# Scores of the first token layer as three fp32r products on 32-row strips, with the order of work laid out anew

## The chip, the cores and the metric

The kernel runs on the 8 cores of one Trainium2 chip. Every core holds 4 of the 32 batch elements and runs the same program; no core talks to another. The metric is the device time of one launch in microseconds, taken on the slowest core.

A core has five engines, each with an instruction queue of its own that is worked in order: TensorE (PE in the profile, with its weight loads listed apart as PEld), VectorE (DVE), ScalarE (ACT), GpSimd (POOL) and SyncE (SP), which only starts DMAs here. They meet at semaphores.

## What is computed

Four cross-attention layers follow one another. Layer 0 attends over the 512 columns of a 128-channel map. Layers 1 to 3 attend over tokens; layer 3 ends in an MLP. The change touches layer 1, whose core is this (NH = 32 query heads, KVH = 8 key heads, 4 query heads to a key head, HD = 16):

```python
q = hidden_state @ Wq + bq
k = encoder_hidden_state @ Wk + bk
v = encoder_hidden_state @ Wv + bv
q = q.reshape(b, l, KVH, GROUPS, HD).transpose(0, 2, 3, 1, 4)
k = k.reshape(b, s, KVH, HD).transpose(0, 2, 1, 3)
scores = jnp.einsum('bkgld,bksd->bkgls', q, k) * scale
attn = jax.nn.softmax(scores + mask, axis=-1)
out = jnp.einsum('bkgls,bksd->bkgld', attn, v)
x = layernorm(out @ Wo + bo + hidden_state) * gamma + beta
```

Here a core has b = 4, and l = s = 128 tokens.

## The kernel before

The 4 batch elements of a core go in two groups of two. Layer and group make a session: sessions 0 and 1 are layer 1, 2 and 3 are layer 2, 4 and 5 are layer 3. Layer 0 comes first and is called session -1. The scores of a session are cut into tiles of 128 rows by 512 columns, one bank of the matmul memory each: 16 tiles to a session of layer 1 and layer 3, 8 in layer 2, 16 for all of layer 0.

**Slots.** All engines walk through the same row of slots, one tile to a slot. For each slot every engine has a fixed list: tile t's scores, maxima and exponentials belong to slot t, its normalisation (`normalise`, POOL, L1312) to slot t+1, its turning (`turn_probs`, PE, L842, four 128x128 transposes) to slot t+3 (TURN). The scores of four tiles are made together (`scores`, L832), and so are their products with the values (`weigh`, L874 in layer 1).

**Jobs.** All other matrix work is a list of jobs. `PLACED` gives each its session and slot: ("q", e, n) and ("k", e, ...) and ("v", e, ...) are pieces of the projections of session e, "x", "c" and "r" turn the inputs, "o" is the output projection. PE makes a job in its slot into one of three banks (`make`, or L72 to L74 where `split_product` records its three matmuls), and ACT or DVE takes it out (`keep`). `KEPT_BY_ACT` says which of the two does it.

**Weights.** Projections are three fp32r matmuls each: high part times high part, high times low, low times high. So each weight piece comes by DMA into `stage`, is rounded to its high part by ACT (L156) or DVE (L158), as `HI_BY_ACT` says, in two cuts of 512 columns, and POOL subtracts to get the low part (L165). `SPLITS` gives the slots, `LO_PACE` how many low parts POOL makes in a slot.

**Scores of layer 1.** Queries stand head by head on partitions: a strip of 32 partitions holds two key heads of 16. `spread_keys` (L217) writes the keys twice with half of each strip zeroed, so that a product over 32 rows sees one key head only. A tile is one key head: four matmuls, one to a query head, of 32 rows, 128 stationary and 128 moving columns in plain fp32. The trace shows each plain fp32 matmul as two records. Four tiles use the four strips, one after another in the order of the instructions. The queries are scaled and biased when they are taken out of the bank (ACT L977, DVE L1105).

What sets the order of the work is this hand-written list and the semaphores; nothing is chosen while the kernel runs.

Of the kernel before, what the change touches and what calls it, by code (L numbers as in the profile page):

```python
# [25 lines left out]
P = 128  # L26
# [144 lines left out]
class Core:  # L171


    def __init__(self, nc, stack, a):
# [12 lines left out]

        self.q0, self.k0 = sb("q0", [P, DC * GP]), sb("k0", [P, 2048])
# [38 lines left out]
    def plan_stream(self):  # L227
# [24 lines left out]
        for name in ("o3", "up0", "up1", "down0", "up2", "down1", "up3", "down2", "down3"):  # L252
# [7 lines left out]
L0_NORMS = {-2: [("stats", 1, 0), ("stats", 1, 1)], -1: [("norm", 1, 0), ("norm", 1, 1), ("stats", 2, 0), ("stats", 2, 1)],  # L260
            3: [("norm_by_dve", 2, 1), ("norm", 2, 0), ("stats", 3, 0)], 4: [("stats", 3, 1)], 6: [("norm_by_dve", 3, 0), ("norm", 3, 1)]}


class Columns:
# [26 lines left out]
    def sources(self, w):  # L291
# [17 lines left out]
PLACED = [(-1, -1, ("Mm", -1, 0)), (-1, -1, ("Mn", -1, 0)), (-1, 1, ("Mm", -1, 1)), (-1, 1, ("Mn", -1, 1)), (-1, 2, ("V", -1, 0)),  # L309
# [50 lines left out]

SPINS = {"fold": 12, "Mm": 0, "Mn": 2, "high": 0}

LATE = set()

RESIDUAL_LEAD = 2

NORMS = {2: ((0, 2), (0, 6), (0, 10)), 3: ((1, 1), (1, 2), (1, 4))}


def at(session, slot):  # L370
# [123 lines left out]
def layers(core, out):  # L494
# [29 lines left out]
    with ExitStack() as stack:  # L524
# [77 lines left out]
        def kv_head(n):  # L602

            return n % 4, n // 4
# [842 lines left out]
```

## Time and profile before

| | us |
|---|---|
| median of 3 runs | 398.19 (398.08 to 398.21) |
| the profiled execution | 401.61 |
| span of its slowest core (core 0), first to last instruction | 399.5 |
| spans of the cores of its die (0 to 3) | 399.0 to 399.5 |
| spans of the other die (4 to 7) | 395.0 to 396.2 |
| PE busy, core 0 | 383.2 |
| POOL, DVE, ACT busy, core 0 | 241.4, 261.9, 229.8 |

In the rows of a profile, busy is the time in which at least one instruction of an engine was under way. PE's instructions overlap, so the time from one start to the next says what one costs. Idle time in square brackets is the gap on that engine ahead of the instruction, and what it waited for.

### The profile page before, as it was taken

The numbers are of one execution on the slowest core, as the hardware profiler recorded it, in microseconds if no ns is written. First come the engines' busy times: TensorE is split into PE (matmuls) and PEld (weight loads), VectorE is DVE, ScalarE is ACT, GpSimd is POOL, SyncE is SP. The second block draws the span as 40 slices with busy tenths as digits, with TensorE's granted clock in tenths as the row PEclk, the third lists the DMA queues.
The fourth block names the chain that finished last, engine by engine and source line by source line (L and its number), as shares of the span: only waits on it lengthen the run. The fifth ranks groups of instructions, "written<-read, shape, count | busy, mean of one in ns | idle before, by whom it ended". The sixth has DMA issues, their size and how long they took to land.

```text
span 399.5 us, 9187 instructions; the slowest of 8 cores (395.0 to 399.5 us)
## 1 busy us (share of the span) xinstructions
PE 383.2 (96%) x3192; PEld 323.0 (81%) x3192; DVE 261.9 (66%) x1029; ACT 229.8 (58%) x762; POOL 241.4 (60%) x221
## 2 busy tenths in 40 slices
PE   7899999799998998999999999989999999999996
PEld 6566797598887997798898889978779998888885
DVE  4878638997989688656434744776882799951302
ACT  2687619989888967759436657677572531201100
POOL 2496965979875539878314429787776955850000
PEclk9999989999999999999999999999999999899999
DMA  7814354121401001533301001120212032400002
GB/s 196 258 9 132 106 137 129 68 94 54 160 2 54 2 2 54 183 109 108 105 2 53 2 2 54 60 100 3 81 54 97 9 107 105 159 0 0 2 0 105
DMA packets 9661, 29.57 MB, mean 74 GB/s; under 512 B 1168, under 2 KB 1552, under 8 KB 9616
## 3 DMA queue, kind: packets, MB, share of 16 engines
q1 hardware_dynamic: 9472, 28.97, 22.6%
q8 instruction: 26, 0.43, 0.4%
q14 instruction: 19, 0.16, 0.1%
q10 hardware_dynamic: 144, 0.02, 0.1%
HBM read 27.94 MB, written 1.05 MB: 73 GB/s over the span
## 4 chain that ended last, share of the span: by engine, by line
PE 80%; POOL 6%; DVE 5%; issue 4%; ACT 3%; DVEq 0%; ACTq 0%; POOLq 0%
PE t_mm L72 15%; PE t_mm L74 14%; PE t_mm L73 14%; PE t_mm L842 9%; PE t_sc L832 4%; PE t_o L852 3%; POOL t_probs L1312 3%; PE t_sc L72 3%; PE t_sc L74 3%; PE t_sc L73 3%; POOL w_lo L165 3%; PE t_o L886 3%; PE t_mm L772 2%; ACT t_probs L1011 2%; DVE t_masked L1155 1%
## 5 line engine op out<-in xcount | busy, mean ns | idle before, releaser
L1312 POOL TENSOR_TENSOR t_probs<-t_probs,t_recip 128x512 f32<-128x512 f32 x96 | 103.3, 1081 | 62.2 <-DVE t_recip L1162 61.6
L165 POOL TENSOR_TENSOR w_lo<-stage,w_hi 128x512 fp32r<-128x512 f32 x74 | 100.7, 1383 | 26.1 <-DVE w_hi L158 19.4
L1011 ACT ACTIVATE t_probs<-t_masked,t_neg_max 128x128 f32<-128x128 f32 (+1 forms) x256 | 106.4, 423 | 6.6 <-DVE t_neg_max L1155 4.2
L1155 DVE CUSTOM_DVE_ANT_0 t_masked<-t_sc,mask 128x128 f32<-128x128 f32 (+1 forms) x256 | 67.2, 319 | 7.8 <-issue 7.7
L72 PE MATMUL t_mm<-turned_hi,w_hi 128*128 128x256 f32 x232 | 68.7, 296 | 0.7 <-DVE turned_lo L1100 0.7
L74 PE MATMUL t_mm<-turned_hi,w_lo 128*128 128x256 f32 x232 | 65.9, 284 | 0.0
L73 PE MATMUL t_mm<-turned_lo,w_hi 128*128 128x256 f32 x232 | 65.9, 284 | 0.0
L842 PE MATMUL t_mm<-identity,t_probs 128*128 128x128 f32 x384 | 58.8, 279 | 6.7 <-POOL t_probs L1312 5.2
L842 PEld LDWEIGHTS t_mm<-identity,t_probs 128*128 128x128 f32 x384 | 43.3, 141 | 20.3 <-POOL t_probs L1312 11.4
L995 ACT ACTIVATE t_probsT<-t_mm 128x512 f32<-128x512 f32 x62 | 36.9, 596 | 33.2 <-PE t_mm L842 32.2
L1011 ACT ACTIVATION_READ_ACCUMULATOR t_probs<-t_masked,t_neg_max 128x1 f32 x256 | 50.0, 195 | 0.0
L72 PEld LDWEIGHTS t_mm<-turned_hi,w_hi 128*128 128x128 f32 x232 | 44.7, 193 | 2.6 <-issue 1.1
L73 PEld LDWEIGHTS t_mm<-turned_lo,w_hi 128*128 128x128 f32 x232 | 44.8, 193 | 0.4 <-issue 0.2
L74 PEld LDWEIGHTS t_mm<-turned_hi,w_lo 128*128 128x128 f32 x232 | 44.7, 193 | 0.0
L158 DVE CAST w_hi<-stage 128x512 fp32r<-128x512 f32 x40 | 33.4, 886 | 1.2 <-PE t_mm L74 0.6
L1169 DVE COPY t_probsT<-t_mm 128x512 f32<-128x512 f32 x34 | 23.0, 676 | 16.3 <-PE t_mm L842 15.9
L453 ACT ACTIVATE t_h<-t_sc,cols 128x256 f32<-128x256 f32 (+1 forms) x16 | 9.2, 575 | 34.7 <-PE t_sc L74 34.7
L72 PE MATMUL t_mm<-w_hi,turned_hi 128*128 128x512 f32 (+1 forms) x64 | 24.2, 378 | 0.0
L1100 DVE TENSOR_TENSOR turned_lo<-t_mm,turned_hi 128x512 fp32r<-128x512 f32 x20 | 13.5, 688 | 14.9 <-ACT turned_hi L973 14.7
L74 PE MATMUL t_mm<-w_hi,turned_lo 128*128 128x512 f32 (+1 forms) x64 | 23.3, 363 | 0.0
L73 PE MATMUL t_mm<-w_lo,turned_hi 128*128 128x512 f32 (+1 forms) x64 | 23.2, 362 | 0.0
L72 PE MATMUL t_sc<-turned_hi,w_hi 128*128 128x256 f32 (+1 forms) x64 | 22.5, 351 | 0.0
(165 smaller groups left out, 805.5 us busy)
## 6 DMA issues: line engine op xcount, KB each, us to landing
stage<-in_weights SPq DMA_DIRECT2D x37, 512.0 KB, 3.7
stage<-in_ctxT SPq DMA_DIRECT2D x4, 512.0 KB, 4.5
l_c_sb<-in_ctx SPq DMA_DIRECT2D x4, 256.0 KB, 6.6
x_cur<-in_x SPq DMA_DIRECT2D x4, 256.0 KB, 6.5
t_r<-in_ctx SPq DMA_DIRECT2D x2, 512.0 KB, 7.8
t_rows<-in_rows SPq DMA_DIRECT2D x1, 832.0 KB, 7.7
t_rows<-in_rows SPq DMA_DIRECT2D x1, 768.0 KB, 4.5
out<-t_probsT SPq DMA_DIRECT2D x3, 256.0 KB, 2.0
```

What stands on the lines that cost most here:

```text
L72: pe.matmul(out, w_hi, m_hi, start=first, stop=False)
L73: pe.matmul(out, w_hi, m_lo, start=False, stop=False)
L74: return pe.matmul(out, w_lo, m_hi, start=False, stop=last)
L158: engine.tensor_copy(hi, source(self.stage(n))).then_inc(self.hi_done[0], 1)
L165: pool.tensor_tensor(lo, source(self.stage(n)), as_f32(hi), ALU.subtract).then_inc(self.lo_done, 1)
L832: last = pe.matmul(scored_to, w, m, start=True, stop=True)
L842: last = pe.transpose(mm[k][:, n * P:(n + 1) * P], probs[:, t % RING, n * P:(n + 1) * P], identity[:, :])
L995: act.activation(probsT[:, t % TURNED, :], mm[k][:, :], ACT.Copy).then_inc(mm_kept[k], 1)
L1011: last = act.activation(probs[:, t % RING, cols], masked[:, t % RING, cols], ACT.Exp, scale=-1.0, bias=neg_max[:, t % RING, n:n + 1], accu ...
L1155: last = dve.tensor_tensor_reduce(out=masked[:, t % RING, cols], in0=sc[t % TOGETHER][:, cols], in1=mask, scale=-1.0, scalar=-MASKED, op0= ...
L1169: dve.tensor_copy(probsT[:, t % TURNED, :], mm[k][:, :]).then_inc(mm_kept[k], 1)
L1312: pool.tensor_tensor(p, p, recip[:, t % RING, 0:H].unsqueeze(2).to_broadcast([P, H, BANK // H]), ALU.mult).then_inc(scaled, 1)
```

## The change

**Scores.** In layer 1 a tile is now a pair of query heads against a pair of key heads: two matmul groups of 128 stationary and 256 moving columns on one strip. The moving operand is the block diagonal that `spread_keys` already makes. The queries and the spread keys are each split into a high and a low fp32r part, and each product is three fp32r matmuls that add up in the bank: q_hi·k_hi, q_hi·k_lo, q_lo·k_hi. For four tiles that is 24 matmuls in place of 16 of plain fp32 (32 records).

**What the split needs.** ACT rounds each of the eight query jobs to its high part and DVE makes the low part; before, each job was taken out by one of the two. Of a key job, DVE writes the spread keys to a new tile `k1_whole`, ACT rounds it (128x512), POOL subtracts. PE waits for POOL (`k1_split`) ahead of a session's first scores. POOL's subtraction stands at the head of the key job's slot, ahead of that slot's normalisation. The scale 1/4 moves from the queries into the mask of halves that spreads the keys.

**Weighing.** The products with the values become 8 matmuls of 256 moving columns in place of 16 of 128, still plain fp32; the rows of Wo are laid out to match by the host.

**Order.** `PLACED`, `SPLITS`, `LO_PACE`, `TURNED_BY_ACT`, `KEPT_BY_ACT`, `WEIGHED_AT`, `HI_BY_ACT`, `AHEAD`, `LATE`, `CLEARED_AT`, `L0_NORMS` and `NORMS` are all new. Most entries move by a slot or two. Six weight pieces go from ACT to DVE for their rounding (ctx 5, k2 0, o3 0, o3 1, up0 0, v2 1) and six from DVE to ACT (kv1 0, q1 1, k3 1, v3 0, up0 1, down0 1). The order of the loads on SP stays.

```diff
-CLEARED_AT = (0, 5)
+CLEARED_AT = (-1, 4)
-LO_PACE = [(1, 3), (4, 2), (4, 4), (1, 2), (2, 4), (1, 0), (1, 4)]
+LO_PACE = [(1, 4), (4, 2), (7, 4), (1, 2), (0, 6), (1, 0), (3, 5)]
-          ... (0, 6, ("q", 1, 0)), (0, 9, ("q", 1, 1)), (0, 9, ("k", 1, 0)), ... (0, 12, ("q", 1, 2)), (0, 12, ("q", 1, 3)),
+          ... (0, 9, ("q", 1, 1)), (0, 6, ("q", 1, 0)), (0, 7, ("k", 1, 0)), ... (0, 7, ("q", 1, 2)), (0, 12, ("q", 1, 3)),
-SPLITS = ... (0, 4, ("k2", 0), None), (0, 8, ("k2", 1), None), ...
+SPLITS = ... (0, 6, ("k2", 0), None), (0, 8, ("k2", 1), None), ...
 scores(first):
+                if layer == 1:
+                    if first == FIRST[e]:
+                        pe.wait_ge(k1_split, e + 1)
+                    (q_hi, q_lo), (k_hi, k_lo) = split_queries(e), split_keys(e)
+                    for h in range(2):
+                        for q, k in ((q_hi, k_hi), (q_hi, k_lo), (q_lo, k_hi)):
+                            for t in range(first, first + TOGETHER):
+                                strip, pair = strip_pair(tile(t)[4])
+                                own = slice(32 * strip, 32 * (strip + 1))
+                                to = sc[t % TOGETHER][:, h * 2 * P:(h + 1) * 2 * P].rearrange("p (o k) -> p o k", o=2)
+                                last = pe.matmul(to, q[own, 2 * pair + h, tokens], k[own, :, tokens], start=k is k_hi and q is q_hi, stop=q is q_lo)
+                                if h == 1 and q is q_lo:
+                                    last.then_inc(scored, 1)
+                    return
-                        if layer == 1:
-                            strip, half = kv_head(n)
-                            w, m = queries(e)[own, h, tokens], keys(e)[own, half, tokens]
 weigh(first):
-                        for h in range(4):
-                            last = pe.matmul(o_ps[h * 32:(h + 1) * 32, strip * P:(strip + 1) * P], values(e)[:, b, 0, g * 32:(g + 1) * 32],
-                                             probsT[:, t % TURNED, h * P:(h + 1) * P], start=n == 0, stop=half == 1, skip_group_check=True)
+                    for half in range(2):
+                        for t in range(first, first + TOGETHER):
...
+                            last = pe.matmul(to, values(e)[:, b, 0, g * 32:(g + 1) * 32], turned, start=half == 0, stop=half == 1, skip_group_check=True)
 ACT, keep(job):
+                if kind == "q" and layer == 1:
+                    act.wait_ge(mm_done, jobs.done(job))
+                    act.activation(split_queries(e)[0][:, job[2], :], mm[k][:, 0:GP], ACT.Identity, bias=core.col("q1", job[2])).then_inc(hi_done, 1)
+                elif kind == "k" and layer == 1:
+                    jobs.wait_kept(act, mm_kept, [job])
+                    act.activation(k1_sb[e][0][:, :], k1_whole[:, :], ACT.Copy).then_inc(k1_hi_done, 1)
 DVE, keep(job):
+                elif kind == "q" and layer == 1:
+                    hi, lo = split_queries(e)
+                    dve.wait_ge(hi_done, rounded.index(job) + 1)
+                    dve.scalar_tensor_tensor(lo[:, job[2], :], mm[k][:, 0:GP], core.col("q1", job[2]), as_f32(hi[:, job[2], :]),
+                                             ALU.add, ALU.subtract).then_inc(mm_kept[k], 1)
-                    core.spread_keys(dve, k_sb[e % 2], mm[k]).then_inc(mm_kept[k], 1)
+                    at_least(dve, k1_split, e)
+                    core.spread_keys(dve, k1_whole, mm[k]).then_inc(mm_kept[k], 1)
 POOL, at the head of a slot, ahead of normalise(t):
+                for job in keeps.get(s, []):
+                    if job[0] == "k" and job[1] < G:
+                        pool.wait_ge(k1_hi_done, job[1] + 1)
+                        hi, lo = k1_sb[job[1]]
+                        pool.tensor_tensor(lo[:, :], k1_whole[:, :], as_f32(hi[:, :]), ALU.subtract).then_inc(k1_split, 1)
```

## Rows read from the trace of the kernel before

**Rows 1.** The page: busy time, share of the span, instructions.

```profile
PE 383.2 (96%) x3192; PEld 323.0 (81%) x3192; DVE 261.9 (66%) x1029; ACT 229.8 (58%) x762; POOL 241.4 (60%) x221
```

**Rows 2.** Busy time by stretch, core 0: window, length, each engine, clock, DMA.

```profile
58.60:98.80 40.20, 36.28 (x401) 30.67 (x400) 32.73 (x195) 37.09 (x148) 32.22 (x30) 0.99 0.28 88
98.80:140.00 41.20, 39.52 (x471) 34.68 (x471) 35.61 (x194) 36.39 (x149) 25.93 (x24) 1.00 0.16 53
140.00:248.00 108.00, 105.74 (x1015) 93.45 (x1014) 63.36 (x310) 69.82 (x250) 62.98 (x56) 1.00 0.18 62
248.00:300.00 52.00, 50.35 (x519) 41.35 (x518) 38.08 (x160) 35.80 (x110) 40.79 (x38) 1.00 0.17 57
300.00:399.50 99.50, 96.42 (x524) 82.36 (x522) 52.65 (x69) 18.66 (x36) 40.84 (x30) 0.96 0.17 59
```

**Rows 3.** The same view of core 4, the last stretch.

```profile
300.00:399.50 99.50, 91.85 (x508) 77.99 (x506) 52.86 (x69) 17.74 (x35) 39.03 (x29) 1.00 0.17 59
```

**Rows 4.** The chain that ended last: start, time, what; layer 1, then later.

```profile
58.63 1.33 PE t_sc L832 x32
...
72.69 0.63 ACT w_hi L156
...
73.39 1.30 POOL w_lo L165
...
93.89 0.59 ACT t_probsT L995
...
131.91 1.10 PE t_sc L832 x32
...
248.38 1.08 PE t_sc L832 x16
```

**Rows 5.** The same chain: a product with 512 moving columns in plain fp32.

```profile
25.28 3.43 PE t_o L852 x8
```

**Rows 6.** PE and ACT in order of time: start, time, line, operation.

```profile
57.40 1.24 PE L722 MATMUL t_mm<-l_WolT,l_c_sb 128*128 128x128 f32 x8
...
111.61 0.28 PE L73 MATMUL t_mm<-turned_lo,w_hi 128*128 128x256 f32 x1
...
112.80 0.28 PE L74 MATMUL t_mm<-turned_hi,w_lo 128*128 128x256 f32 x1
...
92.85 1.15 ACT L156 ACTIVATE w_hi<-stage 128x512 fp32r<-128x512 f32 x2
```

**Rows 7.** Waits between 50 and 142: who, for whom, total, times, longest.

```profile
PE t_mm L842 <- POOL t_probs L1312: 2.4, 5, 0.9
```

**Rows 8.** Single lines: engine, operation, count, ns min/median/max.

```profile
L977 ACT ACTIVATE t_q<-t_mm,cols x2: 463/469/475, 77.8 to 92.5; 128x256 f32<-128x256 f32 x2
L1105 DVE TENSOR_SCALAR q<-t_mm,cols x4: 483/483/483, 52.3 to 57.6; 128x256 f32<-128x256 f32 x4
L158 DVE CAST w_hi<-stage x40: 409/519/1558, 23.4 to 355.9; 128x512 fp32r<-128x512 f32 x40
L165 POOL TENSOR_TENSOR w_lo<-stage,w_hi x74: 1264/1318/1746, 25.1 to 358.6; 128x512 fp32r<-128x512 f32 x74
```

**Rows 9.** DVE by line and shape, 46 to 142: busy, mean ns.

```profile
L158 DVE CAST w_hi<-stage 128x512 fp32r<-128x512 f32 x5 | 3.1, 654 | 0.0
L217 DVE SCALAR_TENSOR_TENSOR t_k<-t_mm,cols,own_half 128x512 f32<-128x512 f32 x1 | 0.8, 750 | 0.5 <-PE t_mm L74 0.5
```

**Rows 10.** DVE and POOL in order of time.

```profile
76.76 1.64 DVE L1243 SCALAR_TENSOR_TENSOR t_r<-t_r,t_c_rstd 128x512 f32<-128x512 f32 x1
...
87.38 0.75 DVE L1243 SCALAR_TENSOR_TENSOR t_r<-t_r,t_c_rstd 128x512 f32<-128x512 f32 x1
```

**Rows 11.** POOL in order of time, and PE's turnings of the tiles it frees.

```profile
76.12 1.74 POOL L165 TENSOR_TENSOR w_lo<-stage,w_hi 128x512 fp32r<-128x512 f32 x1
...
80.56 1.04 POOL L1312 TENSOR_TENSOR t_probs<-t_probs,t_recip 128x512 f32<-128x512 f32 x1 [0.26 <-DVE t_recip L1162]
...
83.72 0.60 PE L842 MATMUL t_mm<-identity,t_probs 128*128 128x128 f32 x4
```

More of the change, by code:

```diff
@@ L185, in __init__ @@
         self.warm = sb("warm", [P, 1])
+        with ExitStack() as first:
+            own = lambda name, width: first.enter_context(nc.sbuf_tensor(name, [P, width], F32R))
+            q1_hi, k1_hi, k1_lo, q1_lo = own("q1_hi0", DC * GP), own("k1_hi0", 2 * GP), own("k1_lo0", 2 * GP), own("q1_lo0", DC * GP)
+            self.q1, self.k1 = (q1_hi, q1_lo), (k1_hi, k1_lo)
         self.q0, self.k0 = sb("q0", [P, DC * GP]), sb("k0", [P, 2048])
@@ L504, in layers @@
     jobs = Jobs(sorted(placed, key=lambda placed: (placed[0], 1 if placed[1][0] == "t" else 0 if placed[1] in AHEAD else 2)), 3)
-    rounded = [job for job in jobs.names if job[0] in ("x", "c", "r", "Mn", "Mm")]
+    rounded = [job for job in jobs.names if job[0] in ("x", "c", "r", "Mn", "Mm") or job[0] == "q" and job[1] < G]
     keeps = {}
@@ L538, in layers @@
             own = lambda name, shape: attention.enter_context(nc.sbuf_tensor(f"t_{name}", shape, F32))
+            with ExitStack() as first:
+                split = lambda name, width: first.enter_context(nc.sbuf_tensor(name, [P, width], F32R))
+                q1_hi, k1_hi, k1_lo, q1_lo = split("q1_hi1", DC * GP), split("k1_hi1", 2 * GP), split("k1_lo1", 2 * GP), split("q1_lo1", DC * GP)
+            q1_sb, k1_sb = [core.q1, (q1_hi, q1_lo)], [core.k1, (k1_hi, k1_lo)]
             q_sb = [core.q0, own("q1", [P, DC * GP])]
@@ L633, in queries, with split_queries, split_keys @@
             return core.q1_view(q_sb[e % 2])
+        def split_queries(e):
+            return [core.q1_view(part) for part in q1_sb[e]]
+        def split_keys(e):
+            return [core.k1_view(part) for part in k1_sb[e]]
         def keys(e):
             layer = SESSIONS[e][0]
-            if layer == 1:
-                return core.k1_view(k_sb[e % 2])
             if layer == 2:
@@ L868, in weigh @@
                 if layer == 1:
[L869 to L875 removed]
+                    for half in range(2):
+                        for t in range(first, first + TOGETHER):
+                            strip, pair = strip_pair(tile(t)[4])
+                            g = 2 * strip + half
+                            turned = probsT[:, t % TURNED, :].rearrange("p (h o q) -> p h o q", h=2, o=2)[:, :, half, :]
+                            to = o_ps[strip * 32:(strip + 1) * 32, pair * 2 * P:(pair + 1) * 2 * P].rearrange("p (h q) -> p h q", h=2)
+                            last = pe.matmul(to, values(e)[:, b, 0, g * 32:(g + 1) * 32], turned, start=half == 0, stop=half == 1, skip_group_check=True)
                 else:
@@ L975, in keep @@
                     act.wait_ge(mm_done, jobs.done(job))
-                    if kind == "q" and layer == 1:
-                        last = act.activation(queries(e)[:, job[2], :], mm[k][:, 0:GP], ACT.Identity, bias=core.col("q1", job[2]), scale=Q_SCALE[1])
-                    elif kind == "q":
+                    if kind == "q":
                         last = act.activation(queries(e)[:, job[2], :], mm[k][:, 0:GP], ACT.Identity,
@@ L1019, in _ @@
             act.wait_ge(core.cols_loaded, 16)
[L1021 to L1023 removed]
+            at_col, width = COLS["q3"]
+            act.mul(core.cols[:, at_col:at_col + width], core.cols[:, at_col:at_col + width], Q_SCALE[3]).then_inc(l0.aux_ready, 1)
             act.activation(core.col("gate"), core.col("gate"), ACT.Tanh).then_inc(l0.aux_ready, 1)
[L1026 removed]
+            act.wait_ge(l0.aux_ready, 2)
             for s in range(-L0_TILES - 2, SLOTS):
```

67 lines of the change are left out of this document (29 added, 38 removed), and 56 rows, old and new, of tables (PLACED, SPLITS).

## The prediction

> **What bounds the kernel now.** I read the page's busy times first: PE is at work 96% of the span, no other engine over 66% [rows 1]. That is an average, so I then took the busy times by stretch. From 140 on PE alone is full: 105.7 of 108.0 us, then 50.4 of 52.0, with 69.8 us or less on any other engine in the first of these [rows 2]. In layer 1, from 58.6 to 140, it is not alone. In the first half ACT has 37.1 of 40.2 us, PE 36.3, DVE 32.7, POOL 32.2; in the second PE has 39.5 of 41.2, ACT 36.4, DVE 35.6 [rows 2]. So the stage that the change edits has three engines near their end at once, and a microsecond taken from PE there need not be a microsecond of the kernel. The chain that ended last confirms it: it passes from PE to ACT and POOL at 72.69, to ACT at 93.89, and between these back to PE [rows 4].
>
> The profiled execution took 401.61 us around a span of 399.5; the median of the runs is 398.19. Part of the 3.4 us between them is the clock of core 0's die: in the last 99.5 us core 0 was granted 0.96 of full speed and PE was busy 96.4 us, core 4 had 1.00 and 91.9 [rows 2, 3]. The change leaves that stretch's matrix work alone, so I work out a difference in the profiled execution and take it off the median.
>
> **The scores themselves.** Layer 1 has eight groups of four tiles. A group is 32 records and holds the chain for 1.10 us, 1.33 where the kernel enters layer 1 [rows 4]. Each strip gets 8 of the 32, so a record costs its strip 1.10 / 8 = 0.138 us. A plain fp32 record of 512 columns alone costs 3.43 / 8 = 0.429 us [rows 5], or 0.107 for 128 columns. The four strips do run side by side, and a strip adds 0.030 us to each record. In layer 3 the same line has 16 records of 256 columns in 1.08 us [rows 4]: 0.270 each against 0.214 alone, 0.056 more.
>
> After the change a strip gets 6 records of 256 columns in fp32r. Such a record costs 0.119 us on the full array: ten starts from 111.61 to 112.80 [rows 6]. No row shows fp32r on a strip. At the bare rate a group takes 6 x 0.119 = 0.71 us; with 0.030 more per record, 0.89; with 0.056 more, 1.05. I take 0.89, as the 0.030 is from the very line and strips that are replaced. That is 0.21 us less for a group, between 0.05 and 0.39. Five of the eight groups lie on the chain (58.63 the first, 131.91 the last, [rows 4]); the other three stand beside ACT and POOL work. So 5 x 0.21 = **1.05 us off**, from 0.25 to 1.95; if all eight counted, 0.4 to 3.1.
>
> The weighing has the same columns in half the instructions. The pair of score rows above says what that is worth: 32 records of 128 columns 1.10 us, 16 of 256 columns 1.08 [rows 4]. I put it at nothing, with 0.02 us a group as its bound. PE's work in the same slots covers it either way.
>
> **What the split adds.** In session 1, ACT rounds four query jobs at 0.47 us where it took out two, and the 512-column keys once, at about 0.58 (half of the 1.15 us of two weight cuts). DVE makes four low parts at about 0.48 where it took out two. POOL subtracts once, about 1.32 [rows 6, 8]. Session 0 has four roundings and its keys more, but they fall in front of 58.6, where ACT's queue is short. In exchange two weight pieces of layer 2 (k2 0 and v2 1, four cuts) go from ACT's queue to DVE's. For the first half of layer 1 that gives:
>
> ACT 37.1 + 2 x 0.47 + 0.58 - 2 x 1.15 = 36.3 us. DVE 32.7 + 2 x 0.48 + 4 x 0.65 = 36.3 us, with 0.65 as the mean of the casts of this part of the kernel [rows 9]. PE 36.3 - 4 x 0.21 = 35.5 us. POOL 32.2 + 1.3 = 33.5 us.
>
> The fullest engine falls from 37.1 to 36.3. The place where this shows is 93.89: there the chain runs on ACT, and the two cuts of v2 1, 1.15 us from 92.85, stand directly ahead of it [rows 4, 6]. They go, and the rounding of a query job may come in. I take **0.6 us off**, from 0 to 1.15.
>
> **Waits that it adds.** (a) POOL must subtract the keys of session 1 at the head of slot 7, ahead of normalising tile 6. POOL waits there for ACT, which first has the exponentials of tile 7 to do; behind it in POOL's queue stand that normalisation and the low parts of k2 0, and PE waits for the normalisation to turn the tile. In the trace tile 6 is normalised by 81.60 and turned at 83.72 [rows 11], so 2.1 us of cover. I put the delay at up to one key subtraction and its wait, 1.8 us, so the cover just holds; without the cover it would cost the full 1.8. (b) On the other side, a pile on POOL goes: at 72.69 the chain waits for ACT's rounding of k2 0 and POOL's low part [rows 4], and in all PE loses 2.4 us in this stretch waiting for POOL's normalisations [rows 7]. k2 0 moves two slots back and the clearing of the value pads one slot forward. So (a) and (b) together lie between 2.4 off and 1.8 on; I take **0.2 off**, near the middle, since the same POOL work still has to pass in the same slots. (c) Entering layer 1, the last query job now passes ACT and then DVE, 0.47 + 0.48 in place of 0.48 [rows 8]. The value job of layer 0 (1.24 us on PE, from 57.40, [rows 6]) stands ahead of the scores and covers 0.95 but hardly the hand-over as well: **0.1 on**, 0.5 if the cover fails. The keys' three steps, 0.75 + 0.58 + 1.32 us [rows 6, 8, 9], are covered by the four query jobs behind them, 48 matmuls of 0.119.
>
> **The rest of the order.** Past 140, PE is idle 2.3 + 1.6 us up to 300 [rows 2]; a new order can win at most that, and it can as well open a gap. I have no row that says which: nothing, from 1.0 off to 1.5 on. SP's loads keep their order, and the six roundings moved each way cancel in number.
>
> **Sum.** -1.05 - 0.6 - 0.2 + 0.1 = -1.75. The profiled execution would take 399.9, the median **396.4 us**.
>
> **A rule against the change.** Four casts go to an engine that has a neighbour. The trace shows what that does: DVE's multiply-add over layer 2's context takes 0.75 us at 87.38, and 1.64 at 76.76, while POOL's subtraction beside it takes 1.74 in place of the usual 1.32 [rows 8, 10, 11]. The casts run from 0.41 to 1.56 [rows 8]. The Trainium skill, "SBUF — State Buffer", section "Who interferes with whom", says that DVE and POOL share a port pair that one instruction holds to its end, that a cast in DVE's two-port mode contends for it, and that ACT waits for no one. The long ends of these rows agree. By that rule a rounding moved from ACT to DVE costs more than the lane time, on both engines; this is the second rival.
>
> **Rivals.** (1) More comes through: the strips run at the bare rate, 0.71 us, and the new order lets all eight groups count. 8 x 0.39 = 3.1, with 0.1 of the rest: 395.0 us. For it: PE is the fullest engine over the whole span [rows 1]. Against it: ACT's and POOL's pieces of the chain.
>
> (2) Slower: DVE becomes the bound of layer 1's first half. It decides from the point where DVE's 33.7 us without the casts, plus four casts, passes ACT's present 37.1: a mean of 0.85 us. At the longest cast, 1.56, DVE would have 39.9 us [rows 2, 8], 2.8 more than the fullest engine now. Against that stand the chain's two score groups of the second half, 0.4. That is +2.4 at its end, +1.6 where I would put it: 399.8 us. For it: the new POOL subtraction is one more neighbour. Against it: the mean in this part is 0.65 [rows 9].
>
> (3) The saving is covered: ACT, DVE and POOL set layer 1's pace, the shorter groups only lengthen PE's waits, and the hand-overs eat the relief: 398.1 us. For it: the 5.6 us that PE is idle in layer 1 already [rows 2].
>
> (4) The change doesn't do what it says: fp32r on strips does not run side by side. 24 x 0.119 = 2.86 us a group, 1.76 more, five or eight times: 407 to 412 us. Against it: the fp32 records on the same strips do overlap [rows 4, 5].
>
> **How the numbers follow.** The forecast has 0.40, (1) 0.18, (2) 0.17, (3) 0.21, (4) 0.04. A measurement of this kernel tells 0.2%, 0.8 us, from no change. Faster: 0.40 + 0.18 = 0.58. Same: 0.21. Slower: 0.21. The range leaves out (4) and the tails of (1) and (2): it goes from 394.2 to 400.0, the forecast's own from 395.3 to 397.4.
>
> **What would show it.** Right, step by step: score groups of 24 records in about 0.9 us; ACT and DVE about even in layer 1's first half; the four moved casts near 0.65; at the first scores a gap of 0.1 on PE. Wrong: groups near 2.9 us; casts above 0.85 with DVE full; PE waiting for POOL around slot 9 of session 0 for more than the 2.4 us it loses now; or PE's idle time past 140 grown by a microsecond or more, which would mean that the new order and not the scores set the result.

## The result, and the profile after

The changed kernel takes **410.98 us** (410.05 to 413.06, 6 runs) against 398.24 (398.08 to 399.38, 6 runs) of the kernel before on the same chip: ratio **1.0324, 95% interval 1.0295 to 1.0353**. I had forecast 396.4. In some executions the cores of a die hold a lower granted clock for long stretches, and the time is 10 us or more longer: these are left out of what follows, which leaves two executions each of e9 and e10 and, of e2, whose median with them is 427.2, four cores of the profiled one. The time is lost on every core alike: the spans are 406.5 to 408.5 us. The page of the slowest one, its span, its busy times and the clock in 40 slices (compare [rows 1]):

```profile
span 408.5 us, 8809 instructions; the slowest of 8 cores (406.5 to 408.5 us)
...
PE 383.2 (94%) x3000; PEld 317.3 (78%) x3000; DVE 269.9 (66%) x1025; ACT 236.9 (58%) x776; POOL 244.4 (60%) x223
...
PEclk9999999999898999989999999999999999999999
```

PE has 192 instructions less and no shorter busy time (383.2 on core 0 of the kernel before, 378.9 on its core 4, where the clock was 1.00). The clock's digits below 9 stand for the slices from 102, 123 and 174 us, in layer 1's second half and layer 2's first session, so I cut the span by stages. Busy time by stretch, from the first scores of a stage to those of the next (entry, session 0, session 1, session 2, sessions 3 and 4 together; the rest is not shown), first core 4 of the kernel before, then core 6 of the changed one (columns as in [rows 2]):

```profile
0.00:57.04 57.04, 53.72 (x273) 39.48 (x273) 39.52 (x105) 32.01 (x71) 38.64 (x46) 1.00 0.51 146
57.04:97.09 40.05, 36.04 (x402) 30.44 (x401) 32.77 (x195) 37.13 (x148) 32.23 (x30) 1.00 0.28 87
97.09:143.20 46.11, 44.45 (x506) 39.16 (x505) 38.90 (x208) 38.16 (x156) 28.21 (x27) 1.00 0.14 47
143.20:173.64 30.44, 28.18 (x289) 24.75 (x288) 21.28 (x105) 22.98 (x91) 23.55 (x21) 1.00 0.34 110
173.64:260.82 87.18, 86.97 (x829) 77.13 (x829) 48.23 (x225) 52.55 (x174) 48.91 (x43) 1.00 0.16 55
```

```profile
0.00:59.20 59.20, 54.58 (x272) 39.47 (x273) 39.15 (x102) 36.45 (x80) 38.70 (x47) 1.00 0.49 142
59.20:100.71 41.51, 36.36 (x336) 28.86 (x336) 36.35 (x196) 36.48 (x147) 33.33 (x30) 1.00 0.25 82
100.71:150.00 49.29, 44.78 (x398) 37.09 (x397) 41.85 (x211) 36.98 (x153) 30.38 (x28) 0.93 0.14 44
150.00:187.15 37.15, 31.27 (x270) 26.49 (x269) 24.10 (x105) 25.43 (x97) 26.11 (x24) 0.95 0.26 93
187.15:274.87 87.72, 86.78 (x830) 77.28 (x829) 49.86 (x226) 51.19 (x171) 47.94 (x43) 1.00 0.16 55
```

The lengths in the second column tell where the time went: +2.2 up to the first scores, +1.5, +3.2, +6.7 and +0.5; what follows is 0.6 shorter. So nearly three quarters of the loss are in sessions 1 and 2, where the clock of this core is below 1.00 as well. The score groups themselves came out as costed; the chain that ended last has four of them (some records are missing from the trace; compare [rows 4]):

```profile
59.20 1.01 PE t_sc L846 x23
...
80.25 0.91 PE t_sc L846 x19
...
114.55 0.92 PE t_sc L846 x20
...
138.76 0.91 PE t_sc L846 x19
```

The waits of PE name the new losses (total, times, longest); in layer 1 before, the longest for POOL was 0.9 us [rows 7]:

```profile
PE t_mm L869 <- POOL t_probs L1348: 8.4, 10, 2.0
PE t_mm L790 <- DVE x_cur L1253: 4.0, 1, 4.0
PE t_mm L869 <- DVE t_probsT L1203: 2.5, 1, 2.5
```

The longest wait of each line is one stop. In order of time (start, duration), L1251 and L1253 being DVE's two multiply-adds of a normalised output, L1348 POOL's normalisation of a tile, L165 a low part:

```profile
102.85 1.04 POOL L1348 TENSOR_TENSOR t_probs<-t_probs,t_recip 128x512 f32<-128x512 f32 x1
102.88 1.56 DVE L1251 SCALAR_TENSOR_TENSOR x_cur<-x_cur,t_mv,t_rows 128x512 f32<-128x512 f32 x1
103.85 3.44 POOL L165 TENSOR_TENSOR w_lo<-stage,w_hi 128x512 fp32r<-128x512 f32 x2
104.47 1.69 DVE L1253 SCALAR_TENSOR_TENSOR x_cur<-x_cur,t_rstd,t_rows 128x512 f32<-128x512 f32 x1
...
108.68 0.52 PE L869 MATMUL t_mm<-identity,t_probs 128*128 128x128 f32 x3 [2.53 <-DVE t_probsT L1203]
...
125.83 2.99 POOL L165 TENSOR_TENSOR w_lo<-stage,w_hi 128x512 fp32r<-128x512 f32 x2
...
128.79 2.48 POOL L1348 TENSOR_TENSOR t_probs<-t_probs,t_recip 128x512 f32<-128x512 f32 x2
130.33 0.94 PE L869 MATMUL t_mm<-identity,t_probs 128*128 128x128 f32 x4 [1.98 <-POOL t_probs L1348]
...
169.24 2.54 POOL L165 TENSOR_TENSOR w_lo<-stage,w_hi 128x512 fp32r<-128x512 f32 x2
169.34 3.98 DVE L1251 SCALAR_TENSOR_TENSOR x_cur<-x_cur,t_mv,t_rows 128x512 f32<-128x512 f32 x1
171.72 1.05 POOL L1348 TENSOR_TENSOR t_probs<-t_probs,t_recip 128x512 f32<-128x512 f32 x1
173.36 0.75 DVE L1253 SCALAR_TENSOR_TENSOR x_cur<-x_cur,t_rstd,t_rows 128x512 f32<-128x512 f32 x1
174.16 0.66 PE L790 MATMUL t_mm<-identity,x_cur 128*128 128x128 f32 x4 [4.03 <-DVE x_cur L1253]
```

At 103 and at 169 a DVE instruction that takes 0.72 us where POOL is idle (e5, below) starts just after one of POOL's and ends 0.55 us behind POOL: at 103 behind one normalisation, at 169 behind two low parts and a normalisation, 3.98 us. The one at 104.47 ends 0.55 us behind the first of two low parts, which ends at 105.6. At 126 two low parts, themselves lengthened, stand in POOL's queue ahead of the normalisation for which PE waits. Behind each stop the granted clock of this core falls to about half, 1.2 in place of 2.4 GHz. The view by stretches again, windows behind the three stops:

```profile
110.00:114.00 4.00, 4.00 (x13) 3.05 (x12) 2.43 (x16) 3.49 (x17) 2.67 (x3) 0.57 0.15 52
...
130.00:134.00 4.00, 3.67 (x25) 2.07 (x26) 3.32 (x26) 3.05 (x14) 2.31 (x3) 0.57 0.42 131
...
174.00:176.00 2.00, 1.84 (x8) 1.61 (x9) 1.22 (x3) 1.14 (x3) 0.00 (x0) 0.73 0.00 0
176.00:178.00 2.00, 2.00 (x6) 1.52 (x6) 0.18 (x1) 0.49 (x1) 1.95 (x2) 0.50 0.66 211
178.00:180.00 2.00, 2.00 (x14) 1.71 (x13) 0.79 (x3) 0.79 (x2) 0.68 (x2) 0.91 0.95 385
```

Missing clock times length is 4 x 0.43 = 1.7 us behind the first and the second, 0.54 + 1.00 + 0.18 = 1.7 behind the third. The three stops of this core are 2.5 + 2.0 + 4.0 = 8.5 us, with the clock 13.7. That is about the whole loss, but it doesn't yet say what caused it: the order, the split, or both.

The other cores have the same three stops to within 0.03 us, but not the same falls of the clock. It fell behind the stop of 4.0 us on all eight cores, behind that of 2.5 on six and behind that of 2.0 on two; on three cores it fell near 74 too, behind two stops of 1.0 and 1.1 us. Core 4, first window:

```profile
110.00:114.00 4.00, 4.00 (x47) 3.15 (x49) 3.59 (x19) 4.00 (x20) 2.87 (x4) 1.00 0.03 7
```

So a stop does not always bring the slow stretch; each fall costs about 1.7 us where it comes.

### The profile page after: what moved, and what is told of

The parts are those of the page before. It is cut to its first block, busy times and chain, and to the rows that moved or that the text cites. A ratio compares the mean times of both kernels' runs of the same rounds, so it can differ in the third digit from the quotient of the medians.

```text
span 408.5 us, 8809 instructions; the slowest of 8 cores (406.5 to 408.5 us)
## 1 busy us (share of the span) xinstructions
PE 383.2 (94%) x3000; PEld 317.3 (78%) x3000; DVE 269.9 (66%) x1025; ACT 236.9 (58%) x776; POOL 244.4 (60%) x223
## 3 DMA queue, kind: packets, MB, share of 16 engines
HBM read 27.94 MB, written 1.05 MB: 71 GB/s over the span
## 4 chain that ended last, share of the span: by engine, by line
PE 68%; POOL 11%; DVE 9%; issue 6%; ACT 3%; DMA 1%; DVEq 0%; ACTq 0%; POOLq 0%
PE t_mm L72 13%; PE t_mm L74 13%; PE t_mm L73 13%; PE t_mm L869 7%; POOL w_lo L165 5%; POOL t_probs L1348 5%; PE t_sc L72 3%; PE t_sc L73 3%; PE t_sc L74 3%; PE t_o L913 2%; PE t_sc L859 2%; ACT t_probs L1042 2%; PE t_o L879 2%; PE t_mm L790 2%; DVE x_cur L1251 2%
## 5 line engine op out<-in xcount | busy, mean ns | idle before, releaser
L1348 POOL TENSOR_TENSOR t_probs<-t_probs,t_recip 128x512 f32<-128x512 f32 x96 | 103.4, 1084 | 75.5 <-DVE t_recip L1196 75.4
L165 POOL TENSOR_TENSOR w_lo<-stage,w_hi 128x512 fp32r<-128x512 f32 x74 | 101.0, 1388 | 22.7 <-DVE w_hi L158 16.2
L1026 ACT ACTIVATE t_probsT<-t_mm 128x512 f32<-128x512 f32 x68 | 40.3, 592 | 27.8 <-PE t_mm L869 27.5
L1042 ACT ACTIVATION_READ_ACCUMULATOR t_probs<-t_masked,t_neg_max 128x1 f32 x256 | 48.9, 191 | 0.0
L1203 DVE COPY t_probsT<-t_mm 128x512 f32<-128x512 f32 x28 | 18.8, 672 | 12.8 <-PE t_mm L869 12.8
L72 PE MATMUL t_mm<-w_hi,turned_hi 128*128 128x512 f32 (+1 forms) x64 | 25.6, 400 | 0.0
L74 PE MATMUL t_mm<-w_hi,turned_lo 128*128 128x512 f32 (+1 forms) x64 | 24.7, 386 | 0.0
L73 PE MATMUL t_mm<-w_lo,turned_hi 128*128 128x512 f32 (+1 forms) x64 | 24.3, 380 | 0.0
L1196 DVE RECIPROCAL t_recip<-t_total 128x4 f32<-128x4 f32 (+2 forms) x96 | 15.8, 165 | 10.9 <-ACT t_probs L1042 9.9
```

The source lines that it names most:

```text
L72: pe.matmul(out, w_hi, m_hi, start=first, stop=False)
L73: pe.matmul(out, w_hi, m_lo, start=False, stop=False)
L74: return pe.matmul(out, w_lo, m_hi, start=False, stop=last)
L165: pool.tensor_tensor(lo, source(self.stage(n)), as_f32(hi), ALU.subtract).then_inc(self.lo_done, 1)
L1026: act.activation(probsT[:, t % TURNED, :], mm[k][:, :], ACT.Copy).then_inc(mm_kept[k], 1)
L1042: last = act.activation(probs[:, t % RING, cols], masked[:, t % RING, cols], ACT.Exp, scale=-1.0, bias=neg_max[:, t % RING, n:n + 1], accu ...
```

## The experiments

The theory at the start (P) was that only the new order of work is at fault. The rival (S) was that the split's extra steps are. Times are medians; ratios are to the kernel before on the same chip.

| run | us | ratio, 95% interval |
|---|---|---|
| e1 new scores, old order | 412.09 | 1.0347 (1.0329 to 1.0364) |
| e2 old scores, new order | see text | see text |
| e3 no low parts beside a root | 405.54 | 1.0183 (1.0166 to 1.0200) |
| e4 PE fed in two of the stops | 408.68 | 1.0266 (1.0251 to 1.0282) |
| e5 POOL waits for the multiply-adds | 408.03 | 1.0235 (1.0220 to 1.0250) |
| e6 e3 and e5 | 404.72 | 1.0154 (1.0136 to 1.0172) |
| e7 e1, queries split by DVE alone | 407.79 | 1.0226 (1.0209 to 1.0243) |
| e8 e7, keys by DVE too | 405.25 | 1.0161 (1.0144 to 1.0178) |
| e9 e7, keys subtracted 2 slots later | 402.3 | two executions |
| e10 e1 without the split | 400.1 | two executions |
| e11 e9, keys 4 slots later, scaling later | 400.91 | 1.0072 (1.0059 to 1.0086) |
| e12 e10, scaling later | 397.69 | 0.9989 (0.9980 to 0.9998) |
| e13 e6, scaling later, layer 1 paced | 400.47 | 1.0069 (1.0049 to 1.0088) |
| e14 e13, sessions 2 and 4 paced | 401.37 | 1.0068 (1.0056 to 1.0080) |
| e15 e13, session 4 paced | 400.56 | 1.0037 (1.0025 to 1.0049) |
| e16 e15 without POOL's waits | 403.51 | 1.0127 (1.0113 to 1.0142) |
| e17 e15, session 0 slower | 412.70 | 1.0343 (1.0323 to 1.0362) |
| e18 before with POOL's waits | 398.87 | 0.9999 (0.9988 to 1.0009) |

**Order or scores (e1, e2).** e1 puts all the tables of before back and keeps the new scores, split and weighing; e2 is the reverse.

```diff
 e1, against the changed kernel (and so for every table of the order)
-LO_PACE = [(1, 4), (4, 2), (7, 4), (1, 2), (0, 6), (1, 0), (3, 5)]
+LO_PACE = [(1, 3), (4, 2), (4, 4), (1, 2), (2, 4), (1, 0), (1, 4)]
```

> The new scores, their splits and the new weighing, on the order of work of the kernel before (all tables as before; the two query jobs of session 1 that ACT alone took out are now taken out as the split wants). Theory P: the 12.7 us come from the new order, which lets POOL and DVE meet in layers 1 and 2 and stops PE three times (2.7, 2.0 and 4.0 us), each stop followed by some 3.4 us at 1.2 GHz. Then this kernel has none of the stops and stands at 396 to 398.5 us. Rival S: the split's own instructions on ACT, DVE and POOL cost the time, in whatever order. Then 405 to 411 us.

> The plain fp32 scores, splits and weighing of the kernel before, on the new order of work (all tables new). Theory P: the stops of PE come with the order: 405 to 412 us. Rival S: without the split's instructions the order costs nothing: 397 to 400 us.

Both are slow, so P alone falls. In e2 the four cores with a granted clock of 0.99 have spans of 405.8 to 407.5 us, 10 to 12 above before's 395 to 396, with stops of 4.0 and 2.3 us in the changed kernel's places. So the order alone stops PE. In e1 the order is the old one and other stops appear. The losses do not add up: each edit alone costs about as much as both together. The timeline of the keys' split there:

```profile
91.08 0.75 DVE L221 SCALAR_TENSOR_TENSOR t_k_whole<-t_mm,cols,own_half 128x512 f32<-128x512 f32 x1 [0.36 <-PE t_mm L74]
91.86 0.63 ACT L998 ACTIVATE k_hi<-t_k_whole 128x512 fp32r<-128x512 f32 x1 [1.73 <-DVE t_k_whole L221]
92.57 1.27 POOL L1402 TENSOR_TENSOR k_lo<-t_k_whole,k_hi 128x512 fp32r<-128x512 f32 x1 [3.06 <-ACT k_hi L998]
93.80 1.49 POOL L1345 TENSOR_TENSOR t_probs<-t_probs,t_recip 128x512 f32<-128x512 f32 x1
...
95.34 0.66 PE L866 MATMUL t_mm<-identity,t_probs 128*128 128x128 f32 x4 [2.63 <-POOL t_probs L1345]
```

POOL stands idle 3.06 us at the head of its slot, waiting for ACT, and the normalisation behind it comes 2.6 us too late for PE. It is wait (a) of the prediction, with its cover gone.

**What the stops cost (e3 to e6).** e3 keeps low parts out of the slots that hold a root for an output of layer 1; e5 makes POOL wait there until DVE is done; e6 has both; e4 puts 8 and 16 matmuls that nobody reads into the second and third stop.

```diff
 e5, POOL, invert_root(u)
+                if u < G * G:
+                    pool.wait_ge(result, normed_units.index(u) + 1)
 e3, POOL, per slot
+                if any(u < G * G for u in outs_at(s)):
+                    count = 0
```

> The changed kernel, but POOL makes no low part of a weight in the four slots in which it inverts the root for an output of layer 1; they come one slot later, behind that slot's normalisation. Theory P: two of the three stops hang on these low parts (2.96 us of them ahead of the normalisation that PE waits for near 129, and 2.5 us beside DVE's multiply-add that takes 3.98 us near 169). The stop of 4.0 us shrinks to 1.5 or less and the one of 2.0 goes, with the slow clock behind them: 403 to 406 us. Rival S, or the stops have another cause: 409.5 to 412 us.

> The changed kernel, with matmuls that nobody reads put on PE ahead of two of its stops: 8 of 128 columns in plain fp32 before the turning of tile 21, 16 before the turning of the second input of session 3 (some 0.21 us each, 1.7 and 3.4 us). They fill time in which PE would stand still. If the clock that falls to 1.2 GHz behind each stop costs 1.7 us each time, the two stretches behind run at 2.4 GHz and the kernel gains 2.5 to 3.5 us: 407.5 to 408.5 us. If the slow clock costs nothing, because other engines set the pace there: 410.5 to 411.5 us.

> The changed kernel with one wait more on POOL: behind the root for an output of layer 1, POOL starts nothing until DVE has finished both multiply-adds of that normalisation. Theory (DVE's multiply-adds stand in the way of, and behind, POOL's low parts on shared memory ports): the multiply-adds take about 0.75 us each in place of 1.5 to 4.0, the stops of PE at 106 and at 170 shrink by 1.5 to 3 us each, and the time is 403 to 406 us against 411. Rival (the multiply-adds are late for another reason, and POOL's wait only delays POOL): their durations hardly fall, 409 to 413 us.

> The changed kernel with POOL's wait behind the roots of layer 1 and, besides, without low parts in the slots that hold such a root. Theory (three stops in the order, each from POOL's low parts): all three stops go, 401 to 404 us, less than either edit alone. Rival (the low parts held back only move to another slot and stop PE there): no less than 405 us.

In e3 the third stop falls from 4.0 to 1.5 us, the second is gone, and the first stays at 2.5 (e16, below, shows what is left beside it): 5.4 us back. In e4 the clock stays at 1.00 behind the two fed stops on all eight cores (it had fallen on two and on all eight), and 2.3 us come back though nothing that PE waits for was touched; two times 1.7 was the most it could be. So the clock is a cost of its own. In e5 all eight multiply-adds take 0.72 to 0.75 us, and the first and third stop shrink to 0.8, but the waiting POOL then does two low parts before a normalisation, and PE stops 3.0 us at 132: moved, not removed, and 408.0 is 2 above what I expected. e6 has no stop over 1.8 us, yet on six cores of the profiled execution the clock still falls once, on five behind stops of 0.8 and 1.5 us at 107 and 109; 404.7 is 0.7 above what I expected.

**The hand-overs of the split (e7 to e9).** In the old order: both query parts by DVE (e7); the keys by DVE too (e8); or, on top of e7, POOL's subtraction of the keys behind the normalisation, two slots later (e9).

```diff
 e9, against e7, POOL (session 0's keys stay at the head of the slot; low_keys is the wait for ACT and the subtraction)
                 for job in keeps.get(s, []):
-                    if job[0] == "k" and job[1] < G:
...
+                    if job[0] == "k" and job[1] == 0:
+                        low_keys(job)
                 for t in tile_at(s, 1):
                     normalise(t)
+                for job in keeps.get(s - 2, []):
+                    if job[0] == "k" and job[1] == 1:
+                        low_keys(job)
```

> The new scores in the order of before, with both parts of the queries made by DVE: no hand-over from ACT to DVE. Theory (the hand-overs of the split stop PE in the old order, first those of the queries at 56, then that of the keys at 86 to 98): the stop at 56 goes, that at 86 to 98 stays, 404 to 409 us against 412. Rival (the queries' hand-over costs nothing; DVE's four more operations do): 412 us or more.

> The new scores in the order of before, with all parts of the split, queries and keys, made by DVE alone: no hand-over at all. Theory (hand-overs are the whole cost of the split in the old order): 396 to 400 us, and the time under slow clock in layer 1 goes. Rival (DVE, with about 37 us of work in the 40 us of layer 1's first half, becomes the engine that PE waits for): 400 to 405 us.

> The new scores in the order of before with both parts of the queries made by DVE, as in the run with 407.8 us, and one thing moved: POOL subtracts the keys of session 1 two slots later and behind that slot's normalisation, so POOL no longer waits for ACT ahead of a normalisation. Theory (the subtraction at the head of its slot is what stopped PE 2.5 us at 90.7 and cost it the clock behind that): the stop and the slow stretch behind it go, 4 to 7 us, 401 to 404 us. Rival (the normalisation is late because the softmax of that tile is late, whatever POOL does first): over 406 us.

The queries' hand-over was worth 4.3 us (412.1 to 407.8; 4.8 by the ratios). Moving the subtraction gave about 5 more: e9 took 401.97 and 402.69. The theory held in both. In e8 no hand-over is left and no stop in layer 1 is over 1.2 us, but the rival held (405.25, just over its range). On core 1, whose clock stays at 1.00, DVE is busy 19.43 of the 20 us from 80 to 100, and session 0 takes 42.96 us against 40.05 before. With the long stops gone, DVE became the bound.

**What the scores alone are worth (e10 to e12).** e10 leaves the split out: all three products use the rounded parts, so the steps on ACT, DVE and POOL are those of before. e12 also moves a step that I had not costed, the one-off scaling of the mask of halves, from slot 2 of layer 0 to slot 8. e11 is the full kernel with that move, and the keys four slots later.

```diff
 e11 and e12, DVE
                 if s + L0_TILES == 2:
...
+                if s + L0_TILES == 8:
                     dve.tensor_scalar(core.own_half[:, :], core.own_half[:, :], Q_SCALE[1], None, ALU.mult).then_inc(l0.masks_made, 1)
```

> The new scores and the new weighing in the order of before, without the split: queries and keys are rounded once, each by the engine that took them out before, and all three products use the rounded parts. The low parts of both, and so the last bits of the scores, are left out. This is what the shorter score groups are worth by themselves. Theory of the prediction (five groups on the chain, 0.21 us each): 396.5 to 397.6 us. More comes through (all eight and the entry): 394.5 to 396.5. Covered by ACT, DVE and POOL (rival 3): 397.8 to 398.8 us.

> The scores and the weighing of the change in the order of before, without the split (low parts of queries and keys left out, as in the run with 400.1 us), and with the one-off scaling of the mask of halves in slot 8 of layer 0 in place of slot 2. Theory (the scaling is what kept the shorter scores from showing): 0.7 to 1.0 us less than that run, 399.0 to 399.4, which is before plus the entry's scatter. Rival (the scaling is hidden, and the shorter groups are covered by ACT, DVE and POOL): 400.0 us as it was.

> The new scores in the order of before, queries split by DVE, the keys of session 1 subtracted four slots later (two in the run with 402.0 us), and the one-off scaling of the mask of halves moved from layer 0's slot 2 to its slot 8. Theory (that scaling, 0.93 us on DVE at 18.6 ahead of a tile's maxima, stops PE 0.8 us at 22; the subtraction still stops it 0.8 us at 97): both stops go, 400.2 to 401.2 us, and no version of this change in this order gets below before, since the split's work itself fills DVE and ACT in layer 1's first half. Rival (the remaining loss is only these two stops, the split's work hides): 398.5 to 400.0 us.

e10 took 400.05 and 400.15 us, above before (398.24 and 398.30 beside it), and outside all three ranges. Its timeline shows why: a scaling of two columns, beside a normalisation on POOL from 19.20, takes 0.93 us, the maxima behind it start at 20.30 and a reciprocal behind these at 20.91, and PE stops for the tile that POOL normalises with it. The first fence is e10, the second e12's scaling in slot 8:

```profile
19.34 0.93 DVE L1329 TENSOR_SCALAR own_half<-own_half 128x2 f32<-128x2 f32 x1
...
20.30 0.69 DVE L1098 TENSOR_REDUCE t_neg_max<-t_sc 128x1 f32<-128x512 f32 x1
20.91 0.15 DVE L1188 RECIPROCAL t_recip<-t_total 128x1 f32<-128x1 f32 x1
...
22.46 1.11 PE L864 MATMUL t_mm<-identity,t_probs 128*128 128x128 f32 x4 [0.81 <-POOL t_probs L1340]
```

```profile
33.16 0.15 DVE L1331 TENSOR_SCALAR own_half<-own_half 128x2 f32<-128x2 f32 x1
```

With the scaling moved, e12 takes 397.69: 2.4 us less, some three times what I expected of it. The first scores start at 57.6 on the mean of the cores in place of 59.2, 1.6 of the 2.4; e10's slowest cores, at 397.7 and 398.0, are ones with a mean clock of 0.996 (it fell behind 20 us), others at 1.000 take 395.6 to 396.7. And here at last the shorter scores show in the whole time, 0.1% below before; the first scores of layer 1 to those of layer 2 take 85.4 us in e10 and in e12 alike. Session 0 of e12 on core 4:

```profile
57.54:97.09 39.55, 35.13 (x337) 28.76 (x337) 32.43 (x195) 36.99 (x148) 32.24 (x30) 1.00 0.28 86
```

PE's busy time falls by 0.9 us, from 36.04, but the stage by 0.5: ACT still has 37.0 of it. The full kernel e11, with the scaling moved and the keys four slots later, stands 3.2 us above e12. That is what the split costs with no stop over 1.1 us left in layer 1: its first scores start 1.1 us later (58.65 on the mean of the cores), session 0 takes 40.96 us on core 4, and on three cores, the slowest, the clock falls once behind the stops near 73.

**The new order without its stops (e13 to e17).** e13 adds to e6 the later scaling and a pace of one low part to a slot in layer 1. The others change the pace further; e16 takes POOL's waits out again.

```diff
 e13, e14, e15 (e16 as e15), e17
-LO_PACE = [(1, 4), (4, 2), (7, 4), (1, 2), (0, 6), (1, 0), (3, 5)]
+LO_PACE = [(1, 1), (1, 1), (7, 4), (1, 2), (0, 6), (1, 0), (3, 5)]
+LO_PACE = [(1, 1), (1, 1), (2, 3), (1, 2), (2, 2), (1, 0), (3, 5)]
+LO_PACE = [(1, 1), (1, 1), (7, 4), (1, 2), (2, 2), (1, 0), (3, 5)]
+LO_PACE = [(0, 1), (2, 2), (7, 4), (1, 2), (2, 2), (1, 0), (3, 5)]
```

> The changed kernel with both edits against collisions (POOL waits behind the roots of layer 1; no low parts in those slots), the scaling of the mask of halves in slot 8, and POOL's pace in layer 1 at one low part to a slot in place of up to four. Theory (what is left in the new order is low parts ahead of normalisations, 1.0 to 1.5 us at 97, 110, 131 and 160, and the scaling): 400 to 403 us against 404.7. Rival (the low parts are only late elsewhere, and layer 2's projections wait for them): 404 us or more.

> The paced new order (400.5 us) with POOL's pace of low parts cut down behind layer 1 as well: at most three to a slot in session 2 and two in session 4, in place of seven and six. Theory (what is left there are piles of low parts: 2.6 us ahead of a normalisation at 156, where PE waits 1.4 us; four in a row, 5.2 us, beside DVE's statistics at 260, which take 2.65 us, where PE waits 0.7 to 1.8 us): both stops shrink, 398.5 to 399.7 us. Rival (spread out, the low parts of layer 2's later weights come too late for PE): 400.5 us or more.

> The paced new order with the pace of session 4 alone cut to two a slot; session 2 stays at up to seven. Theory: the stop at 261 goes, that at 156 stays, 399.2 to 400.2 us. Rival (the low parts of session 4 only meet DVE elsewhere): 400.5 us.

> The kernel with session 4 paced, without POOL's waits behind the roots of layer 1: no low parts in those slots, one to a slot elsewhere in layer 1, so little is left on POOL for DVE's multiply-adds to meet. Theory (the pile was the trouble, not POOL's freedom to go on): within 0.5 us of the run with the waits, a little less where POOL's normalisation starts earlier. Rival (POOL's normalisation itself, 1.04 us, holds DVE's multiply-adds up): 0.5 to 1.5 us more than with the waits.

> The paced kernel with session 4 paced (ratio 1.0037) and low parts in every other slot of session 0 only, up to two a slot in session 1. In the paced kernel POOL is busy nearly without a gap from 82 to 103 us, low part and normalisation in turn, and PE waits 1.0 us for a normalisation at 97. Theory (that stretch of POOL is what is left of the loss in layer 1): the stop at 97 goes, 399.5 us or less, level with before or below. Rival (the low parts then crowd session 1, or the split's work on ACT and DVE is what holds layer 1): 400.5 us or more.

Pacing and the later scaling together gave some 4 us (e13), pacing session 4 perhaps a little more (the intervals touch; ratio 1.0037 in e15, the best kernel that computes the whole), pacing session 2 took it back (e14): PE then waits 1.0 us for a low part at 177. A pace of at most two low parts to a slot in both sessions was laid out twice, with POOL's waits and without, and gave no time: PE waits in it without end for a low part. e17 shows the other wall: with low parts of session 0 put off, PE stands still for 10.6 us up to 118.1. The profile names no releaser; a low part that POOL comes to only then ends about that moment (POOL makes two from 116.76 on), so that cause is likely and not shown. e16 is the cleanest test of the collision. First e16, then e15, the same place:

```profile
103.76 1.04 POOL L1349 TENSOR_TENSOR t_probs<-t_probs,t_recip 128x512 f32<-128x512 f32 x1
103.78 1.57 DVE L1251 SCALAR_TENSOR_TENSOR x_cur<-x_cur,t_mv,t_rows 128x512 f32<-128x512 f32 x1
...
105.39 1.69 DVE L1253 SCALAR_TENSOR_TENSOR x_cur<-x_cur,t_rstd,t_rows 128x512 f32<-128x512 f32 x1
...
109.59 0.63 PE L869 MATMUL t_mm<-identity,t_probs 128*128 128x128 f32 x4 [2.53 <-DVE t_probsT L1203]
```

```profile
103.91 0.75 DVE L1251 SCALAR_TENSOR_TENSOR x_cur<-x_cur,t_mv,t_rows 128x512 f32<-128x512 f32 x1
104.69 0.75 DVE L1253 SCALAR_TENSOR_TENSOR x_cur<-x_cur,t_rstd,t_rows 128x512 f32<-128x512 f32 x1
...
107.97 0.63 PE L869 MATMUL t_mm<-identity,t_probs 128*128 128x128 f32 x4 [0.78 <-DVE t_probsT L1203]
```

Two instructions grow from 1.50 to 3.26 us, and PE's stop from 0.78 to 2.53: the whole growth goes through. The stop is 2.5 us on all eight cores; the clock fell behind it on three of them, and not on the one shown. I expected the waits to be needless here; without them the ratio is 0.9 points higher.

**The same wait in the kernel before (e18).** The edit is e5's.

> The kernel before with POOL's wait behind the roots of layer 1, nothing else. There DVE's second multiply-adds take 0.75 to 1.41 us, but PE's longest stop in layer 1 is 1.0 us. Theory (a collision costs what PE waits for, and no PE stop of the kernel before stands behind these): 397.8 to 398.8 us, no change. Rival (the collisions cost in any order): 396 to 397.5 us, faster than before.

The second multiply-adds, up to 1.41 us before, fall there to 0.75 us too, and the time stays (0.9999). A collision costs what PE waits for behind it. No version that computes the whole came below the kernel before.

## Why the prediction was wrong

**The scores**, 1.05 off: the size of a group was right, 0.89 forecast, 0.91 to 1.01 found, so the strips do run side by side and rival (4) is out; that 411 lies in its range of 407 to 412 is chance. The make-up of the group was another than costed: on core 6 the rounds of four strips start 0.12 us apart (80.40, 80.52, 80.64, 80.76, 80.88), which is the bare rate, and what is over is 0.2 us at the start and the end of a group, not 0.03 to each record. The term was mis-sized all the same. From the first scores to the end of session 1, e12 takes 39.55 + 45.87 = 85.42 us against 40.05 + 46.11 = 86.16: 0.74 for eight groups, and 0.45 in the median. I counted five groups because five lay on the chain, but the shorter groups lengthened PE's waits, as rival (3) has it: in session 0 0.5 of PE's 0.9 us came through and the wait for normalisations grew by 0.4; in session 1 0.24 of 0.75, and the wait for DVE's turned tiles grew by 0.6. Nothing in these runs speaks for a cost of the new weighing.

**The balance of session 0**, 0.6 off: the busy times came out as forecast, ACT and DVE 36.5 and 36.35 in the changed kernel, 36.3 forecast, DVE's by luck. The four moved casts took 0.42 to 1.51 us, 1.01 in the mean, where I had 0.65 and had named 0.85 as a sign of being wrong; the statistics of an output, about 1.1 us, had left the stage. First k2 0, then v2 1:

```profile
L158 DVE CAST w_hi<-stage x2: 415/760/1105, 78.4 to 79.4; 128x512 fp32r<-128x512 f32 x2
...
L158 DVE CAST w_hi<-stage x2: 1006/1256/1507, 95.5 to 96.4; 128x512 fp32r<-128x512 f32 x2
```

The conclusion was wrong. The fullest engine fell by 0.65, from 37.13, and the stage grew by 1.5 us. These three engines near their end did not pace the stage by the fullest of them; hand-overs and stops between them did. Rival (2), DVE as the bound, came true only where DVE was given the whole split (e8).

**Waits (a) and (b)**, 0.2 off: (a) was right for the new order, where the keys are subtracted at 81.27, the normalisation behind ends at 83.55 and PE turns without a stop. In the old order the same step cost about 5 us (e7 to e9), nearly three times its stated price, since I priced the wait and not the clock behind it (on core 0 of e7 the stop is 2.5 us and the clock loses another 3.4 between 88 and 100). (b) was wrong: the pile at 72.69 went, others came, and PE's wait for normalisations up to the end of session 0 is 2.6 us against 2.3 on a core of before.

**(c) Entering layer 1**, 0.1 on: 1.1 on the mean of the cores (59.03 against 57.95; 1.6 against the four cores of before whose clock was 1.00). The last hand-over was covered as costed: PE is idle 0.24 us ahead of the first scores. What I missed lies earlier. The split's other work ahead of layer 1 puts the first scores 1.1 us later (e12 to e11). And the scaling of the mask of halves, named in the diff's description, was never costed; it was worth 2.4 us of the kernel in the old order (e10 to e12).

**The rest of the order**, "nothing, from 1.0 off to 1.5 on": this is the step that failed. I looked for room past 140 only, and added up moved roundings. Not one line of the working asked which POOL operation stands beside or ahead of each DVE normalisation in the new tables, though `LO_PACE` went from 4 to up to 7 low parts a slot in session 2 and the rows had shown a multiply-add of 1.64 us beside a subtraction [rows 10, 11]. From 410.98 the paced kernel with waits and the later scaling came back to 400.5, so 10.5 of the 12.7 us are piles, collisions, the clock behind them and the scaling; what the scaling alone is worth in the new order was not run. The rest, some 2.3, is near what e11 leaves, 2.8: the split's work, 3.2, less the scores' gain. That the two rests have the same cause is argued, not shown.

**The rule against the change** pointed at the mechanism, but I hung it on the four moved casts alone. They did grow, as shown above; the large cost was on the multiply-adds: 0.72 to 0.75 us without a POOL instruction beside them, 1.56, 1.69 and 3.98 with one or more. The Trainium skill, "SBUF — State Buffer", section "Who interferes with whom", says that a DVE instruction with two inputs in that memory contends with a GpSimd instruction that reads it, and with one input outside the two-port modes does not. The first half agrees with these rows; on the second, DVE's residual add from a bank (one input there) keeps its 0.66 to 0.69 us in the changed kernel, also beside a low part (at 100.3 and 166.5).

## What to carry to other kernels

When two engines share something, read the order of a schedule in pairs: which instruction of the one starts while the other's long one runs, and who waits behind. Price a stop of PE with the stretch of slow clock that can follow it, and cost each small one-off instruction by its place in the queue, not by its size. An engine's saving is worth little where another one holds the stage (here 0.74 of 1.7 us came through), so before splitting an operand for a faster matmul, find the engine that has room for the splitting.

## What was unexpected of the hardware

- Waiting for POOL was not over with one instruction: a DVE multiply-add of 0.72 us took 3.98, through two low parts and a normalisation that POOL had queued back to back. It is not always so: another, at 104.47, took 1.69 and got in between two low parts.
- A DVE scaling of 128x2 elements took 0.93 us beside POOL's normalisation and 0.15 us elsewhere.
- The same stop of PE did not have the same sequel on every core. With stops of 4.0, 2.5 and 2.0 us on all eight cores the granted clock fell to half behind them on eight, six and two, each time for about 1.7 us of lost time. In e16 it fell on three of eight behind a stop of 2.5 us, in e6 on five behind stops of 0.8 and 1.5 us close together. Feeding PE with unread matmuls in two of the stops (e4) kept it at 1.00 behind both on all eight.
- fp32r products run side by side on four strips of 32 rows: 24 records of 256 columns in 0.91 us, a round of four strips every 0.12 us, as long as one record on the full array.
